# Graph attention over 8192 nodes on one core: a rebuilt preamble, and x and adj in another row order

### What is the reference?

```python
# x: (8192, 64) float32; adj: (8192, 8192) int32 of 0 and 1; a: (128, 1) float32
def reference(x, adj, a):
    h = jnp.maximum(_layernorm(x, axis=-1), 0.0)      # eps 1e-5
    wh1, wh2 = h @ a[:64, :], h @ a[64:, :]
    e = wh1 + wh2.T
    e = jnp.where(e > 0, e, 0.2 * e)
    scores = jnp.where(adj > 0, e, -9e15)
    attention = jax.nn.softmax(scores, axis=1)
    return x + jax.nn.relu(attention @ h)
```

### Which lines change?

- Node order: a partition now takes 8 consecutive rows of a block row instead of 2, so that x and the output move in packets of 2 KB instead of 512 B. The rows and columns of adj follow: the transposes read `edges` at a step of 4 bf16 elements instead of side by side.
- The first two slots of adj are issued ahead of everything else on GpSimd, and no longer wait for x.
- Mean, square and variance go by quarters. h stays centred and rectified, and rstd goes into the factors of the values. h is normalised and summed by GpSimd during block row 1, and the loop no longer waits for that sum.
- GpSimd forms the products for t, then those for s. The maximum of t over the partitions goes through a transpose and a product on TensorE instead of a GpSimd reduction.
- s is spread by 3 products of 128 x 128 for each chunk, with no transpose and copy ahead of them, instead of one of 128 x 128 and one of 64 x 128.
- GpSimd rounds its own parts of the values to float16, which ScalarE did. Most of VectorE's parts are made inside the first block row.

```diff
-    x_cols = x.rearrange("(g p c) d -> p g (c d)", p=P, c=PAIR)
-    out_rows = out.rearrange("(g p c) d -> p g (c d)", p=P, c=PAIR)
-    adj_rows = adj.rearrange("(g p c) j -> p g c j", p=P, c=PAIR)
+    x_cols = x.rearrange("(b p k) d -> p b (k d)", p=P, k=TILES)
+    out_rows = out.rearrange("(b p k) d -> p b (k d)", p=P, k=TILES)
+    adj_rows = adj.rearrange("(b p k) j -> p b k j", p=P, k=TILES)
...
-            for k, e in ((0, exps[0]), (1, exps[1])):
-                eng.tensor_copy(big[:, slot, k, :, D], e[:, part[i]])
+        def make_big(eng, i, slot, factors, scale):
+
+            for k, (e, f) in enumerate(zip((bexp, dexp), factors)):
+                eng.tensor_scalar(big[:, slot, k, :, D], e[:, part[i]], scale, None, ALU.mult)
                 eng.tensor_tensor(big[:, slot, k, :, 0:D], h[:, part[i]],
-                                  e[:, part[i]].unsqueeze(2).to_broadcast([P, PART, D]),
+                                  f[:, part[i]].unsqueeze(2).to_broadcast([P, PART, D]),
                                   ALU.mult).then_inc(big_ready[i], 1)
...
-            def chunk_pairs(piece):
-                return slice(piece.start // PAIR, piece.stop // PAIR)
-
-            for i, piece in enumerate(pieces):
-                sp.dma_start(pairs(h[:, piece]), x_cols[:, chunk_pairs(piece)]).then_inc(x_in[i], 16)
+            def block_of(piece):
+                return slice(piece.start // TILES, piece.stop // TILES)
+
+            for i, piece in enumerate(quarter):
+                sp.dma_start(blocks(h[:, piece]), x_cols[:, block_of(piece)]).then_inc(x_in[i], 16)
             sp.dma_start(a_b[:], a_row.to_broadcast([P, 2 * D])).then_inc(a_in, 16)
             sp.wait_ge(ext_ready, 2)
-            sp.dma_start(pairs(x_block), x_cols[:, 0:GTILES]).then_inc(x_block_in, 16)
+            sp.dma_start(blocks(x_block), x_cols[:, 0:1]).then_inc(x_block_in, 16)
...
-                    pool.dma_start(edges[:, v, g], adj_rows[:, b * GTILES + g, :, v * SCOLS:(v + 1) * SCOLS]
+                    pool.dma_start(edges[:, v, g], adj_rows[:, b, g * PAIR:(g + 1) * PAIR, v * SCOLS:(v + 1) * SCOLS]
...
-            def add_half(i):
-                n = NC // 4
-                pool.tensor_tensor(h_halved[:, i * n:(i + 1) * n], h[:, i * n:(i + 1) * n],
-                                   h[:, (i + 2) * n:(i + 3) * n], ALU.add).then_inc(h_parts, 1)
+            def normalise():
+
+                for i in DVE_PARTS:
+                    pool.wait_ge(big_ready[i], 2)
+                for i in POOL_PARTS:
+                    pool.wait_ge(big_ready[i], 2)
+                for i in range(2):
+                    pool.tensor_tensor(h[:, half[i]], h[:, half[i]],
+                                       rstd[:, half[i]].unsqueeze(2).to_broadcast([P, NC // 2, D]),
+                                       ALU.mult).then_inc(h_ready, 1)
             def add_chunks():
+
+                pool.wait_ge(h_ready, 2)
+                pool.wait_ge(rests_ready["dve"], 2 * len(DVE_PARTS))
+                pool.wait_ge(rests_ready["pool"], 2 * len(POOL_PARTS))
                 n = NC // 2
+                pool.tensor_tensor(h_halved[:, 0:n], h[:, 0:n], h[:, n:2 * n], ALU.add).then_inc(h_parts, 1)
                 for i in range(1, H_STEPS):
                     n //= 2
-                    pool.wait_ge(h_parts, i + 1)
+                    pool.wait_ge(h_parts, i)
                     dst = h_part[:].unsqueeze(1) if n == 1 else h_halved[:, 0:n]
...
+                    pool.wait_ge(big_ready[i], k + 1)
+                    pool.tensor_copy(val[:, part[i], 0:W], kind).then_inc(near_ready[i], 1)
...
-                make_big(pool, i, 1, (bexp_2, dexp_2))
-
+                make_big(pool, i, 1, (b_one, d_one), SCALE)
+
+            def prods(q):
+
+                pool.wait_ge(kept, q + 1)
+                pool.tensor_tensor(prod_t[:, quarter[q]], h[:, quarter[q]],
+                                   a_b[:, D:2 * D].unsqueeze(1).to_broadcast([P, NC // QUARTERS, D]),
+                                   ALU.mult).then_inc(prod_t_ready, 1)
+
+            def prods_s(q):
+                pool.wait_ge(var_read, q + 1)
+                pool.tensor_tensor(prod[:, quarter[q]], h[:, quarter[q]],
+                                   a_b[:, 0:D].unsqueeze(1).to_broadcast([P, NC // QUARTERS, D]),
+                                   ALU.mult).then_inc(prod_s_ready, 1)
+
+            load(0, 0)
+            load(0, 1)
             pool.memset(ident[:], 0.0).then_inc(ident_zero, 1)
             pool.memset(ident_b[:], 0.0).then_inc(ident_zero, 1)
             pool.wait_ge(ident_zero, 2)
             for eye in (ident, ident_b):
                 pool.affine_select(out=eye[:], in_=eye[:], compare_op=ALU.not_equal, fill=1.0, base=0,
                                    pattern=[[-1, P]], channel_multiplier=1).then_inc(ident_set, 1)
-            pool.wait_ge(x_in[1], 16)
-            load(0, 0)
-            load(0, 1)
             pool.wait_ge(a_in, 16)
-            for i in range(2):
-                pool.wait_ge(kept, i + 1)
-                pool.tensor_tensor(prod_t[:, half[i]], h[:, half[i]],
-                                   a_b[:, D:2 * D].unsqueeze(1).to_broadcast([P, NC // 2, D]),
-                                   ALU.mult).then_inc(prod_t_ready, 1)
-                load(0, 2 + i)
-
-            pool.wait_ge(rstd_ready, 1)
-            pool.wait_ge(prod_ready, 1)
-            pool.wait_ge(prod_t_ready, 2)
-            for i in range(2):
-                pool.tensor_tensor(h[:, half[i]], h[:, half[i]],
-                                   rstd[:, half[i]].unsqueeze(2).to_broadcast([P, NC // 2, D]),
-                                   ALU.mult).then_inc(h_ready, 1)
+            prods(0)
+            prods(1)
+            load(0, 2)
+            prods(2)
+            prods(3)
+            load(0, 3)
+            prods_s(0)
+            prods_s(1)
             load(0, 4)
-
-            pool.wait_ge(h_ready, 2)
-            add_half(0)
-            pool.wait_ge(ext_ready, 2)
-            pool.partition_all_reduce(top[:], ext[:], P, RMAX).then_inc(top_ready, 1)
-            add_half(1)
+            prods_s(2)
+            prods_s(3)
             load(0, 5)
-            pool.wait_ge(exp_scaled, 4)
-            add_chunks()
+            pool.wait_ge(one_ready, 2)
             pool_part(2)
+            pool_rest(2)
             load(0, 6)
-            pool_rest(2)
...
+                if b == H_BLOCK + 1:
+                    normalise()
+                if b == H_BLOCK + 2:
+                    pool.wait_ge(h_sum_ready, 1)
+                    attend(0)
                 combine(b - 2)
                 loads(b, (1, 2))
-                if b == 2:
-                    pool.wait_ge(h_sum_ready, 1)
-                attend(b - 2)
+                if b == H_BLOCK + 1:
+                    add_chunks()
+                else:
+                    attend(b - 2)
...
+            for q in range(QUARTERS):
+                act.wait_ge(centred, q + 1)
+                act.activation(prod[:, quarter[q]], h[:, quarter[q]], ACT.Square).then_inc(squared, 1)
+                act.wait_ge(squared, q + 1)
+                act.activation(h[:, quarter[q]], h[:, quarter[q]], ACT.Relu).then_inc(kept, 1)
             act.wait_ge(var_ready, 1)
             act.activation(std[:], var[:], ACT.Sqrt).then_inc(std_ready, 1)
...
-
-            act.wait_ge(h_parts, H_STEPS + 1)
-            body(0, {2: lambda: nearest(2), 3: lambda: nearest(3), 6: lambda: nearest(4), 10: lambda: nearest(5),
-                     12: lambda: nearest(6), 16: lambda: nearest(7), 26: row_exps})
+            body(0, {3: lambda: nearest(1), 7: lambda: nearest(3), 14: lambda: nearest(5), 26: row_exps})
...
-                                       edges[:, v, k // PAIR, k % PAIR, w * UCOLS:(w + 1) * UCOLS].bitcast(BF16),
+                                       edges[:, v, k // PAIR, k % PAIR, :].bitcast(BF16)[:, w:w + SUB * (P - 1) + 1:SUB],
...
+            pe.wait_ge(ext_ready, 2)
+            pe.transpose(ext_psum, ext[:], ident[:]).then_inc(ext_turned, 1)
+            pe.wait_ge(peaks_ready, 1)
+            pe.matmul(top_psum, ones[0:2, :], peak_diag[0:2, :], start=True, stop=True).then_inc(top_spread, 1)
+
             pe.wait_ge(parts_ready, 3)
-            pe.transpose(s_psum[:, 0:P], s_parts[:, 0:2, :], ident_b[:])
-            pe.transpose(s_psum[0:NC, P:2 * P], s_parts[:, 2, :], ident_b[:]).then_inc(s_turned, 1)
-            pe.wait_ge(pick_ready, 1)
-            pe.wait_ge(s_t_ready, 2)
             for g in range(GROUPS):
                 if g >= 2:
                     wait_s_row(pe, g - 1)
                 for c in range(g * GC, (g + 1) * GC):
                     o = c % (2 * GC) * P
-                    pe.matmul(row_psum[:, o:o + P], pick[:, c:c + 1].to_broadcast([P, P]), s_t[:, 0, :],
-                              start=True, stop=False)
```

(185 more changed lines are left out.)

31 lines of the change are left out of this document (4 added, 27 removed).

### What did one profiled run look like?

One profiled execution on the slowest core, in us unless ns is written; L12 is line 12 of the kernel. 1 busy time (PEld: TensorE's weight loads), 2 busy tenths in 40 slices (PEclk: granted clock), 3 DMA queues, 4 the chain that ended last, 5 costly groups with the idle time before them and its releaser, 6 DMA issues.

```text
span 716.4 us, 23213 instructions
## 1 busy us (share of the span) xinstructions
PE 627.1 (88%) x10372; PEld 607.5 (85%) x10372; DVE 558.2 (78%) x890; ACT 582.2 (81%) x591; POOL 312.5 (44%) x351
## 2 busy tenths in 40 slices
PE   0119899999999999999999998999989998999894
PEld 0004599999999999999999997998889998999893
DVE  4993898979888888888888876787767776687766
ACT  1404699999997999799989997799878988599950
POOL 3873888526533753365326523363325433131000
PEclk9999999999999999999999999999999999999998
DMA  7998999999999999999999999999999999999930
GB/s 146 103 105 81 97 87 87 103 107 107 106 118 113 107 108 116 115 107 107 114 117 107 107 109 121 107 107 108 119 112 107 106 108 123 107 107 107 114 47 17
DMA packets 80933, 74.99 MB, mean 105 GB/s; under 512 B 4416, under 2 KB 80320, under 8 KB 80832
## 3 DMA queue, kind: packets, MB, share of 16 engines
q0 software_dynamic: 69632, 67.13, 100.5%
q1 hardware_dynamic: 11200, 6.36, 3.9%
HBM read 272.70 MB, written 2.10 MB: 384 GB/s over the span
## 4 chain that ended last, share of the span: by engine, by line
PE 79%; DVE 8%; issue 7%; ACT 4%; POOL 2%; POOLq 0%; DVEq 0%; ACTq 0%
PE acc L680 63%; PE turned L667 16%; ACT work L617 4%; POOL work L483 1%; DVE mean L772 1%; DVE h L774 1%; DVE s L795 1%; DVE var L778 1%; DVE work L783 1%; DVE t_raw L804 1%; DVE s_raw L793 1%; DVE quo L788 1%; ACT val L589 0%; DVE last L913 0%; DVE s_parts L797 0%
## 5 line engine op out<-in xcount | busy, mean ns | idle before, releaser
L617 ACT ACTIVATE work<-s_row,t 128x1024 int8<-128x1024 f32 x512 | 541.6, 1154 | 37.7 <-DVE work L855 25.9
L680 PE MATMUL acc<-val,work 128*128 128x130 f16 x8192 | 521.3, 220 | 0.0
L680 PEld LDWEIGHTS acc<-val,work 128*128 128x128 fp8e5 x8192 | 488.2, 98 | 0.0
L438 POOL DMA_DIRECT2D edges<-in_adj x256 | 184.1, 722 | 281.9 <-PE turned L667 220.9
L854 DVE TENSOR_TENSOR work<-turned,work 128x512 int32<-128x512 int32 x256 | 176.7, 690 | 127.4 <-PE turned L667 123.0
L667 PE MATMUL turned<-ident_b,edges 128*128 128x128 bf16 x2048 | 163.8, 220 | 55.0 <-issue 24.9
L667 PEld LDWEIGHTS turned<-ident_b,edges 128*128 128x128 bf16 x2048 | 128.3, 98 | 59.1 <-issue 57.1
L859 DVE TENSOR_TENSOR seen<-turned,seen 128x512 int32<-128x512 int32 x256 | 175.1, 684 | 0.0
L855 DVE SCALAR_TENSOR_TENSOR work<-work,turned 128x512 int32<-128x512 int32 x256 | 173.4, 677 | 0.0
L637 ACT ACTIVATE last<-acc 128x390 f32<-128x390 f32 (+1 forms) x42 | 15.5, 477 | 23.4 <-PE acc L680 23.4
L450 POOL TENSOR_TENSOR last<-last,coef 128x2080 f32<-128x2080 f32 x7 | 25.8, 3681 | 3.5 <-ACT last L637 3.3
(11 more groups left out here) (106 smaller groups left out, 193.2 us busy)
## 6 DMA issues: line engine op xcount, KB each, us to landing
edges<-in_adj POOLq DMA_DIRECT2D x256, 256.0 KB, 54.0
last<-in_x SPq DMA_DIRECT2D x8, 256.0 KB, 16.2
out<-last SPq DMA_DIRECT2D x8, 256.0 KB, 10.6
h<-in_x SPq DMA_DIRECT2D x2, 512.0 KB, 5.0
a_b<-in_L_gnn_a SPq DMA_DIRECT2D x1, 64.0 KB, 7.2
h<-in_x SPq DMA_DIRECT2D x1, 0.5 KB, 8.4
```

Of the source, the lines that this page charges most:

```text
L438: pool.dma_start(edges[:, v, g], adj_rows[:, b * GTILES + g, :, v * SCOLS:(v + 1) * SCOLS]).then_inc(slot_in[v], 16)
L617: ins = act.activation(side[:, :, c], s_row[:, b * ROWS:(b + 1) * ROWS], ACT.Sign, bias=t[:, chunk:chunk + 1], scale=1.0)
L680: ins = pe.matmul(acc[:, bank, o:o + 2 * W], mask[:, k * P:(k + 1) * P, c], (val1, val2)[m][:, u * PAIR + c, :], start=u == 0 and c == 0 a ...
```

### How fast was the old version?

| What | us |
|---|---|
| median of 3 runs (lowest to highest) | 718.28 (718.08 to 718.52) |
| the profiled execution itself | 718.06 |
| span of its trace | 716.4 |
| TensorE busy in the span | 627.1 |
| products that spread s: start of the first to end of the last | 50.9 to 79.1 |
| first mask product (`acc<-val,work`) starts | 82.38 |
| DMA moved in 680 to 690, and in 690 to 700 | 85 and 8 GB/s |
| last mask product ends | 704.24 |

### What was expected?

DMA was taken to set the end: adj's stream from 688 us less 38 (early issue 9.7, holes 12, packets 20, less about 4 for competition) to 650, plus a 28 us tail: 678 us, between 665 and 692.

### Did it help?

Run time went down by 3.6%.

The changed kernel takes 692.74 us (median of 4 runs, 692.58 to 694.0), the kernel before 718.4 us beside it (718.08 to 718.9): a ratio of 0.9642, with a 95% interval of 0.9625 to 0.9659. It is 25.7 us faster; 678 us were forecast, and 692 was the upper end of the range.

What follows compares the result with a forecast made beforehand.

Steps and rivals of the forecast that it cites:

- That DMA sets the end: Whole kernel: DMA transfers set the end, adj ending near 650 us; TensorE's own bound lies lower, at 663 us.
- some 15 us of slack: TensorE's path: first mask product near 65 us, own bound 663 us, so the preamble's own gain is largely hidden.
- the tail behind it: From the end of adj's transfers to the end of the span: 28 us, forecast to stay.
- The holes of the preamble: Between 60 and 105 us engines move 79 to 93 GB/s instead of 107; filling most wins 12 of 16 us.
- The early issue: Start of the kernel: adj's first load issued at about 1 us instead of 10.7, worth 9.7 us.
- The packets: Block rows: 2 KB packets for x and output win back 2.5 of 4.3 us each, 20 us in all.
- The slower case: Transposes on TensorE: strided `edges` reads lengthen 2048 weight loads by 50 ns, adding 102 us, about 765 us; chance 0.07.

### Why was the prediction right on the path and wrong in size?

**The main cause.** The time follows the end of adj's transfers, which comes 25 us before the end of the span in both kernels, near 691 us before and near 666 after; the change keeps the transfers going. Before, GpSimd issued the sixth slot of adj only at 68 us, behind a reduction over the partitions, with GpSimd idle for 16 us around it, when the DMA engines had run dry (7 GB/s from 65 to 70 us). They moved 86 GB/s from 60 to 105 us and 100 from there to 180; after, with that slot issued at 46.7 us, 107 in both. That makes 1.47 MB or 13.7 us. With GpSimd's refills moved late again in the changed kernel it went from 692.7 to 707.3 us, which is 14.6 of the 25.7 us gained.

**That DMA sets the end, with TensorE's start off the path: right.** The loop started at 68.86 instead of 82.38 us, where about 65 was forecast. With its start put off by 10.3 us, by doubled products, the kernel took 694.95 us: 2.2 more. The forecast gave TensorE some 15 us of slack. It also read the end of the transfers as 688 us and the tail behind it as 28; they were 691 and 25, which cancels.

**The holes of the preamble, 12 of 16 us to be won: right, somewhat low.** Putting holes of that size back cost 14.6 us.

**The early issue, 9.7 us less 4 for the competition of adj with x: right in the net.** (The forecast took these 4 us off the packets' 20; they are set against the early issue here, since it is there that x and adj compete.) With the first loads put back to 12.2 us the kernel took 698.83 us, 6.1 more: over the first 20 us it moved 0.60 MB less, 5.6 us' worth, though the loads came 10.8 us later. In those 20 us x's 2 MB need the engines too.

**The packets, 2.5 us for each block row and 20 in all: the step that failed.** The forecast held the time of a block row bound by DMA, 82.7 us, against the 78.4 us that adj's 8.39 MB need at 107 GB/s, laid the 4.3 us between them to small packets, and counted on more than half of them back. After the change the packets are four times as large and block rows are still 81.9 us apart: 0.7 to 0.8 us came back, not 2.5. The rest is other traffic. The 107 GB/s are not adj's alone, since the instruction queue's 1.36 MB flow in them too: a block row's share of 0.17 MB is an estimated 1.6 us. That leaves 81.9 - 78.4 - 1.6 = 1.9 us for the 0.52 MB of x and output, which take engine time at any packet size. (At 107 GB/s they would take 4.9 us, but that rate is adj's, counted in bytes written as fp8, while 272.70 MB are read for 75 MB moved; with x and output in the stream the engines reach 168 GB/s, from 650 to 656 us after.) With four small transfers in place of each one of a block row, and the first load of x left alone, the kernel took 701.07 us, 8.3 more, of which adj's stream shows 5 to 6 and the last store 1.5. So this term was too large by about 12 us. With 8 in its place the forecast would have been 690 us, inside its range; this term put it outside.

The Trainium skill, "DMA: Bandwidth & Descriptors", section "Why small descriptors are slow (HBM only)", gives a fixed cost of about 3 cycles for each packet beside one cycle per 32 bytes; by it 2 KB would cost 67 cycles in one packet and 76 in four, 13% more. On the 1.9 us that x and output take in a block row this is an estimated 0.3 us; the trace has 0.7 to 0.8, so by this estimate the fixed cost is a part of it, and no run here shows the rest.

**The slower case, weight loads of the transposes lengthened by 50 ns each by the stride of 4: did not happen.** They do take longer, 114 instead of 98 ns on average, but the products they belong to take 220 ns as before, and block rows bound by TensorE stay at 73.35 us (73.3): the extra 16 ns lie under other products.

**What stays open.** The single runs add up to 6.1 + 14.6 + 8.3 = 29.0 us against 25.7 measured; the terms overlap, and how was not parted. The bytes of the two traces close better: the changed kernel is ahead by 6.9 us' worth at 60 us and by 20.7 at 180 us, which leaves some 4 of the stream's 25 us for all that comes later, the larger packets above all. Which part of the rebuilt preamble brought the sixth slot forward was not tried by itself: the reduction taken off GpSimd, the sum of h put off, or VectorE's smaller steps. Nor was the spread of s; the doubled products only bound what it gives through TensorE's start.

### What carries over to other kernels?

Where the queue of loads is the bound, count bytes by windows and look for the first moment at which it runs dry: the engine that issues the loads must get to the next one before that, whatever other work it has. Before laying a gap to packet size, take off what the other queues' bytes need, at a rate read from the trace for them. An early issue pays only if the work that it delays, here GpSimd's first instructions and x, is not what the next loads wait for.

### What did the runs show that was not expected?

- The same early issue that is worth 6.1 us in the changed kernel made the old one 9.1 us slower (727.65 us). GpSimd's first `affine_select` began at 10.18 us in the old kernel, at 19.39 with adj issued ahead of it, and at 18.92 in the changed one, in which VectorE does not wait for it before its work on x. GpSimd was idle ahead of it for 9.0 us in the old kernel and 10.0 in the changed one with adj's first loads put back, where only x was loading, and for 10.4 to 12.6 us in the runs with adj's loads issued first; the code has it wait for nothing there but two memsets. The Trainium skill, "GPSIMD Engine Reference", section "Instruction dispatch", says that the first call of freshly loaded code pays about 6 us with no visible instruction; the traces have 9 to 13 us, and no run here shows what fills them.
- x's first load in 512 B packets and 16 calls, beside adj, was issued over 26 us and cost 9.8 us of the kernel's time. In the old kernel three calls of the same packets were issued in 2.6 us with adj held back and in 2.7 us with adj issued first. So the number of calls goes with the delay, not the packet size alone; 16 calls with large packets were not tried.
- The last 7 to 9 us of adj's stream run at half rate: a share of 0.53 to 0.56 and 51 to 66 GB/s from 684 to 690 us before, 0.55 to 0.63 and 53 to 59 GB/s from 658 to 664 us after, where the full share is 1.12. Whether half of the engines are done early was not looked at, and no run tried to level this.
